# Rounding the FFN weights inside the attention batches, running from attention into the FFN without a break, and normalising rows on ScalarE

**Profile.** One profiled execution on the slowest core, in us unless ns is written; L12 is line 12 of the kernel. 1 busy time (PEld: TensorE's weight loads), 2 busy tenths in 40 slices (PEclk: granted clock), 3 DMA queues, 4 the chain that ended last, 5 costly groups with the idle time before them and its releaser, 6 DMA issues.

```text
span 1762.4 us, 22915 instructions
## 1 busy us (share of the span) xinstructions
PE 1588.3 (90%) x8282; PEld 741.9 (42%) x8282; DVE 1277.9 (73%) x2331; ACT 874.6 (50%) x1572; POOL 486.5 (28%) x385
## 2 busy tenths in 40 slices
PE   4899999999999899999899998556799999999996
PEld 3433433433433333333333432133355555555554
DVE  6688789789799799799799788799653353353354
ACT  4267666566576566566566576522222222222221
POOL 5111203203213213213213213656422222222222
PEclk8799999999999999999999999678899999999999
DMA  3312012112112112212212212323011011021020
GB/s 118 80 28 61 22 45 77 37 44 74 41 42 67 50 40 60 59 40 58 61 40 56 63 40 88 102 85 95 1 72 48 25 72 48 25 72 49 24 96 24
DMA packets 75006, 98.29 MB, mean 56 GB/s; under 512 B 15623, under 2 KB 40199, under 8 KB 74889
## 3 DMA queue, kind: packets, MB, share of 16 engines
q1 hardware_dynamic: 74892, 96.83, 18.6%
HBM read 50.09 MB, written 16.78 MB: 38 GB/s over the span
## 4 chain that ended last, share of the span: by engine, by line
PE 69%; DVE 17%; issue 5%; ACT 3%; POOL 3%; SPq 2%; DMA 1%; POOLq 0%; DVEq 0%; ACTq 0%
PE side L949 18%; PE ring L1370 17%; PE contexts L1019 10%; PE down_sums L1385 9%; PE scores L1007 7%; DVE maxima L807 5%; PE maxima_scores L988 4%; DVE w_magic L131 2%; ACT probs L722 1%; DMA k_stack<-qkT 1%; DVE ctx_raw L832 1%; POOL y L553 1%; PE maxima_scores L992 1%; DVE w_magic L133 1%; DVE denominators L827 1%
## 5 line engine op out<-in xcount | busy, mean ns | idle before, releaser
L807 DVE TENSOR_REDUCE maxima<-maxima_scores 128x1 f32<-128x512 f32 x1024 | 658.1, 682 | 101.1 <-PE maxima_scores L988 97.1
L722 ACT ACTIVATE probs<-scores 128x512 f32<-128x512 f32 x1024 | 550.1, 600 | 305.5 <-PE scores L1007 304.6
L988 PE MATMUL maxima_scores<-k_stack,q_stack 64*128 64x512 f16 x1024 | 327.6, 386 | 22.5 <-DVE maxima L807 22.2
L1007 PE MATMUL scores<-q_stack,k_stack 64*128 64x512 f16 x1024 | 322.2, 387 | 20.2 <-ACT probs L722 19.5
L1019 PE MATMUL contexts<-probs,v_one 128*32 128x512 f32 x2048 | 277.9, 614 | 25.2 <-DVE ctx_raw L832 19.4
L1315 DVE SCALAR_TENSOR_TENSOR fuse<-ring,up_scale,gate 128x512 f32<-128x512 f32 x96 | 72.0, 750 | 262.8 <-PE ring L1370 261.1
L1216 POOL TENSOR_TENSOR fuse_low<-fuse,fuse_high 128x512 fp32r<-128x512 f32 x96 | 122.9, 1280 | 368.3 <-ACT fuse_high L1250 368.3
L1007 PEld LDWEIGHTS scores<-q_stack,k_stack 64*128 64x128 f16 x1024 | 64.6, 94 | 335.5 <-ACT probs L722 222.5
L1385 PE MATMUL down_sums<-down_q,fuse_high 128*128 128x512 f32 x384 | 171.7, 447 | 29.7 <-POOL fuse_low L1216 29.7
L535 POOL TENSOR_TENSOR denominators<-denominators,reciprocals 128x512 f32<-128x512 f32 x32 | 40.8, 1276 | 434.1 <-ACT reciprocals L676 434.1
L1385 PE MATMUL down_sums<-down_q,fuse_low 128*128 128x512 f32 x384 | 155.8, 406 | 0.0
(11 more groups left out here) (179 smaller groups left out, 2354.1 us busy)
## 6 DMA issues: line engine op xcount, KB each, us to landing
q_stack<-qkT SPq DMA_DIRECT2D x192, 64.0 KB, 2.0
k_stack<-qkT SPq DMA_DIRECT2D x192, 64.0 KB, 2.0
x_rows<-in_L_attn_hidden_states SPq DMA_DIRECT2D x9, 1024.0 KB, 5.3
x_rows_ffn<-middle_rows SPq DMA_DIRECT2D x9, 1024.0 KB, 5.6
x_residual<-in_L_attn_hidden_states SPq DMA_DIRECT2D x32, 256.0 KB, 2.9
middle_rows<-y SPq DMA_DIRECT2D x32, 256.0 KB, 3.1
x_residual_ffn<-middle_rows SPq DMA_DIRECT2D x8, 1024.0 KB, 7.9
out_rows<-y_ffn SPq DMA_DIRECT2D x32, 256.0 KB, 2.2
```

The source lines that it names most:

```text
L722: act.activation(probs[:, n % 2, j, :], work[(b * (GH * STEPS) + GH * n + j) % RING][:], ACT.Exp, scale=float(D) ** -0.5).then_inc(p_full, 1)
L807: dve.tensor_reduce(maxima[:, g % 2, at:at + 1], bank[:], AX.X, ALU.max).then_inc(rot_free, 1)
L988: mm = pe.matmul(bank[:], q_st[half, s, qc * P:qc * P + P], k_st[half, s, :], start=True, stop=True)
L1007: mm = pe.matmul(work[i % RING][:], k_st[half, s, c * P:c * P + P], q_st[half, s, :], start=True, stop=True)
```

**Old kernel.**

- time before, median of 3 runs: 1765.99 us (1763.43 to 1769.02)
- profiled execution, its own time: 1764.2 us
- span of that execution in the trace: 1762.4 us
- TensorE busy: 1588.3 us, 90%
- VectorE busy: 1277.9 us, 73%
- ScalarE busy: 874.6 us, 50%
- GpSimd busy: 486.5 us, 28%
- end of the last attention batch's contexts: 1124.5 us
- start of FFN batch 0's first product: 1180.4 us
- start of FFN batch 1's first product: 1290.5 us

**Task.**

```python
x = hidden_states                                   # 8 x 512 x 512, fp32
a = layernorm(x)
q, k, v = a @ Wq + bq, a @ Wk + bk, a @ Wv + bv     # split into 32 heads of 16
p = softmax(q @ k.T / 4)                            # per head, 512 x 512
x = x + layernorm((p @ v) @ Wo + bo)
h = layernorm(x)
r8 = lambda w: w.astype(float8_e4m3fn).astype(float32)
gate = silu((h @ r8(gate_w)) * gate_scale)          # 512 -> 1536
up = (h @ r8(up_w)) * up_scale
x = x + layernorm(((gate * up) @ r8(down_w)) * down_scale)
```

**Patch.**

1. The 36 tiles are rounded one at a time, five in each attention batch (one in the last), in buffers that the start of the kernel had used. Each passes through six places, at the steps in the table: loaded (SyncE), power cut out and scaled (two `tensor_scalar` on VectorE), added and subtracted (two operations on GpSimd), multiplied (ScalarE), overflow folded in (two on GpSimd), and sent to DRAM as fp16 (SyncE). Nothing is rounded after the last batch's step 6.
2. In step 14 of the last batch SyncE loads the rows of FFN batch 0, the three rounded weights and the scales. VectorE widens the 12 tiles of `down` in step 24, and normalises the rows in steps 26 and 27; TensorE turns them in steps 28 to 31.
3. FFN batch 0 starts behind the last contexts. The last four output blocks stand behind its third gate and up, in the banks of `down_sums`, and its `down` products come one f-block later than in the other batches.
4. The 8 normalisations of rows in an attention batch go to ScalarE (x at n = 6 to 9, y at n = 18, 19, 21, 22); GpSimd makes the offset, mean times rstd, behind each power.
5. The turning of the next batch's rows starts at step 12, the odd contexts are read one maximum earlier, the k weights are scaled on VectorE at the start, and the last FFN batch turns no rows.

```diff
-    XT0 = 13
+    XT0 = 12
...
+        if n >= STEPS - T and b == B - 1:
+            out.append((("f", n - STEPS + T), b))
...
+    RAW_AT, MAGIC_AT, SUM_AT, BIG_AT, ROUND_AT, STORE_AT = (
+        (1, 6, 11, 20, 26), (2, 7, 12, 22, 27), (3, 8, 13, 23, 28), (4, 9, 14, 24, 29), (5, 11, 15, 25, 30), (6, 12, 16, 26, 31))
...
+                j = job_at(RAW_AT, b, n)
+                if j is not None:
+                    if j:
+                        sp.wait_ge(quant, j)
+                    sp.dma_start(w_raw, jobs[j][0]).then_inc(raw_in, 16)
+                j = job_at(STORE_AT, b, n)
+                if j is not None:
+                    sp.wait_ge(quant, j + 1)
+                    sp.dma_start(jobs[j][1], w_out).then_inc(quant_out, 16)
+                if n == 14 and last:
+
+                    sp.wait_ge(side_free, side_at[("k", KC - 1), b] + 1)
+                    sp.wait_ge(rot_free, rot_at[("x", T - 1), b] + 1)
+                    sp.wait_ge(rows_out, T * 16)
+                    sp.dma_start(ffn.x_rows[:], middle[1].rearrange("(t p) h -> p t h", p=P)).then_inc(ffn.x_in, 16)
+                    sp.wait_ge(quant_out, len(jobs) * 16)
+                    sp.dma_start(ffn.gate_q[:], gate_d.rearrange("(c p) i -> p c i", p=P)).then_inc(ffn.w_in["gate"], 16)
+                    sp.dma_start(ffn.up_q[:], up_d.rearrange("(c p) i -> p c i", p=P)).then_inc(ffn.w_in["up"], 16)
+                    gate_s, up_s, down_s = ffn_scales
+                    sp.dma_start(ffn.gs_in[:], gate_s.rearrange("(f p) -> p f", p=P), allow_slow_non_contiguous=True).then_inc(ffn.s_in, 16)
+                    sp.dma_start(ffn.us_in[:], up_s.rearrange("(f p) -> p f", p=P), allow_slow_non_contiguous=True).then_inc(ffn.s_in, 16)
+                    sp.dma_start(ffn.ds_rows[:], down_s.partition_broadcast(P)).then_inc(ffn.s_in, 16)
+                    sp.dma_start(ffn.down_in[:], down_d.rearrange("(f p) h -> p f h", p=P)).then_inc(ffn.w_in["down"], 16)
+                if n == 18 and b + 2 < B:
                     sp.wait_ge(rot_full, rot_at[("x", T - 1), b + 1] + 1)
                     load_x(b + 2)
 
...
+            pool.wait_ge(ln_rstd[name], n + 1)
+            pool.tensor_tensor(a["offset"][:], a["mean"][:], a["rstd"][:], ALU.mult).then_inc(ln_offset[name], 1)
...
+        def weight_sum(j):
+            pool.wait_ge(magic, j + 1)
+            pool.tensor_tensor(w_raw, w_raw, w_magic, ALU.add).then_inc(summed, 1)
+            pool.wait_ge(summed, j + 1)
+            pool.tensor_tensor(w_raw, w_raw, w_magic, ALU.subtract).then_inc(rounded, 1)
+
+        def weight_round(j):
+            pool.wait_ge(big, j + 1)
+            pool.tensor_tensor(w_magic, w_magic, w_magic, ALU.subtract).then_inc(not_number, 1)
+            pool.wait_ge(not_number, j + 1)
+            if j:
+                pool.wait_ge(quant_out, j * 16)
+            pool.tensor_tensor(w_out, w_raw, w_magic, ALU.add).then_inc(quant, 1)
...
-        for c in range(KC):
-            pool.tensor_tensor(probs[:, 1, c, :], probs[:, 1, c, :], factor[:, 1, :].bitcast(F32), ALU.mult).then_inc(k_scaled, 1)
...
+                if last and n == 27:
+                    pool.wait_ge(ffn.ln_step["in"], AGGR)
+                    pool.tensor_tensor(ffn.norms["in"]["rstd"][:], ffn.norms["in"]["varpe"][:], minus_half[:], ALU.pow).then_inc(ffn.ln_rstd["in"], 1)
...
+        def normalise(name, rows, done, n, t):
+            act.wait_ge(ln_offset[name], n + 1)
+            act.activation(rows[:, t, :], rows[:, t, :], ACT.Identity, bias=norms[name]["offset"][:, t:t + 1],
+                           scale=norms[name]["rstd"][:, t:t + 1]).then_inc(done, 1)
...
                 if XT0 <= n < XT0 + T and not last:
                     turned_high(b + 1, n - XT0)
+                if n in (6, 7, 8, 9) and not last:
+                    normalise("in", x_rows, xn_ready, b + 1, n - 6)
+                if n in (18, 19, 21, 22) and b:
+                    normalise("out", y, yn_ready, b - 1, (18, 19, 21, 22).index(n))
                 if n % 8 == 4:
                     contexts_even(b, n // 8)
-                if last and n > STEPS - EARLY:
-                    rounding.overflow(act, n - (STEPS - EARLY) - 1)
+                j = job_at(BIG_AT, b, n)
+                if j is not None:
+                    act.wait_ge(rounded, j + 1)
+                    act.mul(w_magic, w_raw, 1.1 * 2.0 ** 119).then_inc(big, 1)
+                if last and n >= STEPS - T:
+                    p = rot_at[("f", n - STEPS + T), b]
+                    toks = slice((n - STEPS + T) * P, (n - STEPS + T) * P + P)
+                    act.wait_ge(rot_full, p + 1)
+                    act.mul(ffn.xT_h[:, :, toks], rot[p % RING][:].rearrange("p (c t) -> p c t", c=KC), XS).then_inc(ffn.xTh, 1)
 
...
+            for i, done in enumerate((q_scaled, k_scaled)):
+                for c in range(KC):
+                    dve.tensor_tensor(probs[:, i, c, :], probs[:, i, c, :], factor[:, i, :].bitcast(F32), ALU.mult).then_inc(done, 1)
...
+                if last and n == 26:
+                    first_rows()
+                if last and n == 24:
+                    dve.wait_ge(ffn.w_in["down"], 16)
+                    for f in range(ffn.F):
+                        dve.tensor_copy(ffn.down_q[:, f, :], ffn.down_in[:, f, :]).then_inc(ffn.down_ready, 1)
+                if last and n == 27:
+                    dve.wait_ge(ffn.ln_rstd["in"], 1)
+                    for t in range(T):
+                        dve.tensor_scalar(ffn.x_rows[:, t, :], ffn.x_rows[:, t, :], ffn.norms["in"]["mean"][:, t:t + 1],
+                                          ffn.norms["in"]["rstd"][:, t:t + 1], ALU.subtract, ALU.mult).then_inc(ffn.xn_ready, 1)
...
-                    if n in (6, 7) and k in (2, 3) and not last:
-                        normalise("in", x_rows, xn_ready, b + 1, 2 * (n - 6) + k - 2)
...
-                    if n in (19, 20) and k in (1, 2) and b:
-                        normalise("out", y, yn_ready, b - 1, 2 * (n - 19) + k - 1)
...
-                    if n % 8 == 0 and n and k == len(items) - 1:
+                    if n % 8 == 0 and n and k == 2:
...
+                j = job_at(MAGIC_AT, b, n)
+                if j is not None:
+                    dve.wait_ge(raw_in, (j + 1) * 16)
+                    dve.tensor_scalar(w_magic.bitcast(I32), w_raw.bitcast(I32), 0x7F800000, None, ALU.bitwise_and).then_inc(power, 1)
+                    dve.wait_ge(power, j + 1)
+                    dve.tensor_scalar(w_magic, w_magic, 2.0 ** -6, 1.5 * 2.0 ** 20, ALU.max, ALU.mult).then_inc(magic, 1)
...
+        def last_out():
+            for t in range(T):
+                take_out(SIDES + t, B, t)
+                dve.wait_ge(side_free, SIDES + t + 1)
+                stats("out", y, t)
+            moments("out", B - 1)
...
+        def last_blocks():
+            pe.wait_ge(side_free, SIDES)
+            pe.wait_ge(c1_out, ODD0 + B * O * 2)
+            for t in range(T):
+                for c in range(KC):
+                    side_piece(SIDES + t, B, ("o", t), c)
...
+                if first and f == 3:
+                    shared.last_out()
+                if first and f == 6:
+                    shared.last_normalise()
...
-            if first and f % QF == 0:
-                pe.wait_ge(rounding.quant, rounding.gate_up_jobs[f // QF])
-            if f == 0:
-                pe.wait_ge(xTl, (b + 1) * KC)
+            if first and f == 0:
+                pe.wait_ge(w_in["gate"], 16)
+                pe.wait_ge(w_in["up"], 16)
+                pe.wait_ge(shared.rot_free, shared.rot_items)
...
+            if first and f == 0:
+                pe.wait_ge(f_down_ready, F)
+                pe.wait_ge(shared.side_free, shared.side_items)
...
-                if 0 < f < F - 1:
+                if first and f == 2:
+                    shared.last_blocks()
+                if first and f >= 2:
+                    down(b, f - 2, first)
+                if not first and 0 < f < F - 1:
                     down(b, f - 1, first)
...
-        transposes(0, 0, True)
-        transposes(0, 1, True)
```

383 lines of the change are left out of this document (151 added, 232 removed).

**Effect.** The kernel now needs 2.2% less time.

The changed kernel takes 1726.28 us in the median of 4 runs (1724.81 to 1726.54), the kernel before on the same days 1764.71 (1762.79 to 1769.02): ratio 0.978 (95% interval 0.9765 to 0.9796). It is faster by 38 us, where 60 were forecast; 1726 lies in the range, in the half that was rival 2's, and outside the 1692 to 1720 that the forecast itself claimed. By the sign that the prediction set itself the forecast fell: batches 1 to 6 take 139.25 us in the mean (137.8 to 140.4), and it was to fall at 139.

What follows compares the result with a forecast made beforehand. The prediction took attention and FFN batches to be bound by TensorE, with a hole between them. Its sum was 1764.2 - 86.0 + 8.6 + 17.5 = 1704.3, with 1.8 for the median 1706 us; range 1680 to 1734.

Steps and rivals of the forecast that it cites:

- rival 2: Attention batches pay 6 us each, through two locked pairs or GpSimd holding up ScalarE's multiplication: 1731 us; chance 0.20.
- the sign that the prediction set itself: The forecast falls if a middle batch takes 139 us or more, or the stretch to FFN batch 1 stays above 110.
- the passage: From the last contexts to FFN batch 1: 166.0 us before, 80.0 after, a gain of 86.0.
- The last batch: Last attention batch: loads, casts and the rounding and normalisations that leave it sum to +8.6 us.
- (a): Last batch: seven loads issued at step 14 delay the maxima; stall taken as 6 us, plus 2 for a falling clock.
- (b): Last batch, step 24: 12 casts of `down` on VectorE at 0.45 each, 5.4 us, all on the path.
- rival 3: Last batch: loads starve the stacks for 20 us instead of 6, four casts locked, 4 us more: 1724 us; chance 0.07.
- (c): Last batch: no rounding in steps 27 to 31, y normalisations off VectorE, earlier contexts: together -4.8 us.
- The seven batches: The seven attention batches before the last: 1.2 for pairs, 3.1 for ScalarE, -1.8 for contexts; +2.5 us each, 17.5 in all.
- ScalarE's places: Attention batches: ScalarE's new work costs +1.4 at step 12, +0.7 at 18, +0.7 at 19 to 22, +0.3 at 4: 3.1 us.
- The odd contexts: Attention batches: read one maximum earlier, they give back 1.8 of the 2.6 us that TensorE waits for them.
- rival 5: Attention batches: the lock takes every pair, 14.3 us a batch on TensorE's path, nothing back: 1789 us, slower; chance 0.03.

Runs made afterwards that it cites:

- blocks: The changed kernel with the last four output blocks ahead of the first gate and up of FFN batch 0, as before the change: 1740.34 us.
- scales_late: The changed kernel with the two scale vectors (1536 pieces of 4 bytes each) loaded at step 22 of the last batch, not 14: 1719.82 us, single run.
- normdve: The changed kernel with the eight row normalisations of a batch back on VectorE at their old steps: 1727.01 us.
- nopairs: The changed kernel without the two `tensor_scalar` of each rounded tile on VectorE, so weights are not rounded: 1699.86 us.
- s4f: The changed kernel with pairs at 3, 7, 12, 19, 29, last-batch loads spread, casts moved into FFN batch 0, fills ahead in SyncE's queue: 1679.01 us.

**Why the prediction was right, and where it was not.**

The profiled execution is 22 us above the sum's 1704.3, and 21 of them are batches 1 to 6. That 1726 is still in the range is owed to the passage, which came out within 0.6, and to a range that had room for rival 2.

**The passage: right.** 80.0 forecast, 79.4 measured, and the waits in it are the ones of the sum: for `fuse` of block 0 1.27 (8.8 less 7.2 less the entry is 1.1), for the emptied bank 0.83 (0.7). The blocks run shows that 18 of the 86 us are the order of the blocks and not only that no rounding is left.

**The last batch: +11.4 against +8.6.** (a) 6 and 2 forecast, 4.5 and 0.8 at steps 18 and 19 measured. The sum of the arrival was right: 24.3 us behind the issue before it forecast, 23.9 measured (1101.21 to 1125.07), and by its own numbers the stall was 4.8, which I rounded up to 6. Its terms were not all right. In the fullest 9 us the bytes went at 403 GB/s and not 348, which makes 15.0 us for 17.3; the pieces cost 3.3 for 4. For the 1.5 of the fill and the 1.5 of the landing I had no row: SyncE took 5.1 us to issue the fill (1116.24 to 1121.36), beside bytes that were still under way. The pieces were enough to make the maxima late: without them the loads just fit (scales_late). (b) The casts, 5.4 forecast, cost 5.5, and that is luck: twelve free ones take 4.1, at 0.33 each where I had 0.45, and the two that GpSimd held up add 2.15, which I had only in rival 3. (c) Of -4.8 came -2.5, at 29 and 30, and not as I had it: before the change TensorE waits for no rounding in these two steps, it runs them at a clock of 0.50 and 0.67 (contexts of 1.93 and 1.94 us), now at 1.00. Against it stand this batch's own pair at step 2 (+1.6), which I had left out, and +1.1 at 27, where TensorE is still at the lower clock behind the casts: in normdve the clock is 1.00 there, and the 1.1 are gone.

**The seven batches: the step that failed.** +2.5 a batch forecast, 6.0 measured in six, 0.2 in batch 0. The sentence that failed is: "At 2 and 27 the free time and the banks swallow the pair; at 22 nothing does, and 1.2 of it stays." Measured: 2.05 at 2, 1.32 at 27, 1.8 at 22, and 0.7 at 7 and 8, where I had nothing (nopairs): 5.9 for the 1.2 of the sum. My 1.1 us of free time came from a step with a side item and nothing else on VectorE, and I used it for steps that also hold row statistics and takes. The price of the pair by itself was right: 0.86 free, 1.98 and 2.64 locked, between the ends of the earlier trace rows. But of the three that I took as locked two were, and the dearest was not one of them. In batch 0 the pairs cost much the same; that it came out even is the clock, which no term of the sum had.

The Trainium skill (SBUF — State Buffer, section "Who interferes with whom") also says that a VectorE instruction with two inputs in SBUF contends with a GpSimd instruction that reads SBUF. The trace agrees: the sum of 128 x 4 numbers took 0.97 us instead of 0.14. I had looked at the pairs alone.

**ScalarE's places, 3.1 forecast: 2.9.** At 18 and 19 0.9 (1.4 forecast for 18 to 22), at 4 0.29 (0.3), at the reads of step 12 1.75 (1.4; the wait itself is 1.4).

**The odd contexts, -1.8 forecast: about -2.5.** The three waits of before are gone (0.68, 1.61 and 0.31 us at 7, 15 and 23 of the fifth batch): -0.71, -1.97 and -0.38, with +0.61 and +0.62 behind the first two; the pair at 7 hides 0.7 of it. At 15 two edits act together, since the read also stood behind the last copy of turned rows, which is now a step earlier; no run separates them.

**Rivals.** Rival 2's 1731 came nearest, with its 6 us a batch: two locked pairs, as it said, and a free pair on a full engine, which it had not. Its second half, GpSimd holding up ScalarE's multiplication, cost the 0.29 at 4 and no more. The lock of rival 5 did not take every pair.

**Still open.** Why the clock falls in the last step of some batches and not of others, behind the same wait; no run was made for it. 1.5 us in each of seven batches is the largest thing left. s4f, with one long last step of seven, had luck in this in its profiled execution, which was the fastest of its four.

**What to carry to other kernels.**

Before work is put on an engine "with slack", take its idle time step by step at the very places, in the trace, and not from the stage's share: here two equal pairs cost 0 at step 12 and 2 us at step 2. Then subtract the traces step by step: what a step gives may come back three steps later as another wait (here 1.7 us, from VectorE to a DMA behind a queue), and the price of a place is known only when it was measured there. Put the granted clock beside each step before a difference is laid to an edit: here it is the 1.5 us of a last step, most of what made batch 0 come out even, and 3.6 us in the last batch (2.5 less at 29 and 30, 1.1 more at 27). And in a queue that issues in order, put what is waited for ahead of what waits.
